# A gated block on one core: causal rows added by DVE, the self-attention shift on POOL, new engine lists

## The chip, the core and the metric

The kernel runs on one core of a Trainium2 chip. The metric is device time in microseconds (us) of one execution, as the median of several. The engines are PE (TensorE, matrix products), DVE (VectorE), ACT (ScalarE), POOL (GpSimd) and SP (SyncE, which here only issues DMAs). Each engine works through its own list of instructions in order and waits on semaphores for the others.

## The reference, cut to what matters

32 sequences of 64 tokens with 128 features go through a gated cross-attention, then a gated layer: self-attention with 16 heads of 64, and a mixture of 8 experts. Only the self-attention's softmax and its neighbours are touched in what they compute.

```python
x = x + tanh(g_xattn[0]) * xattn(layernorm(x), ctx, mask, ...)   # 16 heads of 8
# inside the second layer, h = layernorm(layernorm(x))
q, k, v = heads(h @ Wq), heads(h @ Wk), heads(h @ Wv)            # (B, 16, 64, 64)
q = l2norm(q) * q_scale
k = l2norm(k) * k_scale
logits = jnp.einsum('bhid,bhjd->bhij', q, k) * 10.0
logits = jnp.where(causal, logits, -1e9)
attn = jax.nn.softmax(logits, axis=-1)
out = jnp.einsum('bhij,bhjd->bhid', attn, v)                     # then @ Wo, layernorm,
moe = sum over 8 experts of gate * (gelu(h @ w1 + b1) @ w2 + b2) # then layernorm, gate, residual
```

## The kernel before

The 2048 tokens are 16 tiles of 128 tokens, two sequences each. The program has two phases.

The first phase takes the tiles through cross-attention and self-attention in a pipeline written out by hand. `body(t)` of each engine is called for t = 0 to 22; in call t an engine handles, for every lag k from 0 to 7, its share of tile t - k. `has(t, k)` says whether that tile exists. So in each call, here called a stage, up to eight tiles are in work at different steps, and the order of the blocks in `body` is the order in which the engine takes them. An engine that waits holds up all that stands behind it in its list.

Names begin with the step: `x_` is cross-attention, `a_` normalization and the projections of q, k and v, `b_` the self-attention's softmax and what follows, `g_` the gate of the experts. In cross-attention PE writes scores into `ps_s` (L887), DVE adds the mask row (L646) and takes the maximum (L655), POOL subtracts it (L388), ACT exponentiates (L498), PE turns the probabilities (L848), ACT copies them (L504), and PE weights the values (L972, L978). DVE then normalizes (L705, L707), PE multiplies by Wo (L988), and DVE makes `x1` (L614).

For self-attention PE projects q, k and v (L836 to L838), ACT squares q and k (L501, L521), DVE sums (L689, L622) and multiplies by the inverse norm (L701, L633). PE turns q and k through the one bank pair `ps_t` (L848) and ACT copies them out (L455 into `a_qT`, L468 into `a_kT`); POOL multiplies `a_qT` by the scale (L379). PE then writes the causal rows into `ps_s` as a product of an identity with `causal_r` (L930), and adds the scores onto them (L938). DVE takes the maximum out of `ps_s` (L680) and subtracts it, again out of `ps_s`, into `b_sh` (L682); ACT exponentiates (L512), DVE sums (L611) and inverts (L625), POOL divides (L375), PE turns, ACT copies (L485) and PE weights the values into `ps_s` (L962), which must wait until DVE has read the scores of the next tile out of it. ACT copies the result (L515), PE multiplies by Wo (L871), DVE normalizes it (L641), PE turns it (`b_turned`, L945), ACT scales it (`b_scaled`, L494), PE makes the gate logits (L953).

In the first stages ACT also rounds the weights (`high`, L445) and DVE subtracts the rounded from the whole (`low`, L604), at the ends of the lists of t = 1 to 5. SP loads the inputs of tile t + 2 when tile t's are used up; one semaphore `inputs_in` for each buffer counts the four transfers of a tile (x, context and two halves of the mask), so every reader waits for all four.

The second phase, 4 groups of 512 tokens through 8 experts, starts when the gates of all tiles are made; nothing in it is touched.

Of the kernel before, what the change touches and what calls it, by code (L numbers as in the profile page):

```python
# [12 lines left out]
P = 128  # L13
S = 64
# [21 lines left out]
def gated_block(nc, consts, x, ctx_in, mask, g_xattn, g_ffn, xwq, xbq, xwk, xbk, xwv, xbv, xwo, xbo,  # L36
# [21 lines left out]
    with ExitStack() as stack:  # L58
# [30 lines left out]
        ident_r = sb("ident_r", [P, P], F32R)  # L89
        causal_r = sb("causal_r", [P, C, S], F32R)  # L90
# [93 lines left out]
        def over(name, shape, dt=F32):  # L184
# [3 lines left out]
            for n in shape[1:]:  # L188
# [18 lines left out]
        inputs_in = [sem(f"inputs_in{p}") for p in range(2)]  # L207
# [9 lines left out]
                 "k_rnorm k_normed k_turned k_copied q_scaled v_projected v_copied b_scored b_maxed "  # L217
                 "b_shifted b_exped b_summed b_sum_inv b_probs b_probs_turned b_probs_copied b_weighted b_attended "
                 "b_out b_stats b_moments b_rstd b_normed b_turned b_scaled h_high h_low "
                 "g_projected g_biased g_maxed g_exped g_sum_inv g_done x_log_var a_log_var b_log_var "  # L220
                 "q_log k_log ").split()
# [18 lines left out]
        def done(eng, product, value, alone=False):  # L240

            if isinstance(value, int):
                if value > 0:
                    eng.wait_ge(s[product], min(value, TILES))
            elif alone:
                hold(eng, s[product], value)
            else:
                eng.wait_ge(s[product], value)  # L250

        def counts(eng, t, p, used):

            n = {k: t + 1 - k if isinstance(t, int) else eng.snap(t + (1 - k)) for k in used}
            return n, [(p + k) % 2 for k in range(7 + 1)]

        def run_tiles(eng, body):

            for t in range(TILES + LAGS - 1):
                body(t, t % 2, t)  # L260

        def inputs_of(eng, t, k, p):

            if isinstance(t, int):
                return 64 * ((t - k) // 2 + 1)
            return eng.snap(32 * t + (64 - 32 * (p + k)))

        def has(static, k):

            return static is None or 0 <= static - k < TILES  # L270
# [15 lines left out]
        def _(sp):  # L286
            def load(t, p):

                sp.dma_start(x_in[:, p, :], x_t[bass.ts(t, P)]).then_inc(inputs_in[p], 16)
                sp.dma_start(c_in[:, p, :], c_t[bass.ts(t, P)]).then_inc(inputs_in[p], 16)  # L290
                for h in range(2):
                    sp.dma_start(m_in[h * S:(h + 1) * S, p, :, :], m_t[:, bass.ts(t, 2), :]).then_inc(inputs_in[p], 16)


            sp.dma_start(cst[:, :], consts).then_inc(xw_in, 16)
            sp.dma_start(x_in[:, 0, :], x_t[0:P]).then_inc(inputs_in[0], 16)
            sp.dma_start(xw[:, 0, :], xwq).then_inc(xw_in, 16)
            sp.dma_start(xw[:, 2, :], xwv).then_inc(xw_in, 16)
            for h in range(2):
                sp.dma_start(m_in[h * S:(h + 1) * S, 0, :, :], m_t[:, 0:2, :]).then_inc(inputs_in[0], 16)  # L300
# [8 lines left out]
            load(1, 1)  # L309
# [5 lines left out]
            with sp.Fori(0, TILES // 2 - 1) as j:  # L315
                i = 2 * j
                for p in range(2):
# [35 lines left out]
        def _(pool):  # L353
# [3 lines left out]
            
            def body(t, p, static):
                n, at = counts(pool, t, p, (0, 1, 2, 3, 4, 5, 7))
                if has(static, 7):  # L360
                    done(pool, "b_scaled", n[7], alone=True)
                    pool.tensor_copy(h_hi[:, bass.ts(t - 7, P)], b_hT[:, :]).then_inc(s["h_high"], 1)
                if static == 1:
                    pool.wait_ge(setup_cols, 6)
                if has(static, 1):
                    hold(pool, inputs_in[at[1]], inputs_of(pool, t, 1, at[1]))
                    done(pool, "x1_made", n[3])
                    pool.tensor_tensor(x_keep[:, at[1], :], x_in[:, at[1], :], tg_bo[:, :], ALU.add).then_inc(s["x_biased"], 1)  # L368
                if has(static, 7):
                    done(pool, "h_high", n[7], alone=True)  # L370
# [6 lines left out]
                if has(static, 4):  # L377
# [3 lines left out]
                if has(static, 3):  # L381
                    done(pool, "a_scaled", n[3], alone=True)
# [3 lines left out]
                if has(static, 2):  # L386
# [3 lines left out]
                if static == 1:  # L390
                    pool.wait_ge(setup_cols, 4)
                if has(static, 1):
                    done(pool, "xk_copied", n[1])
                    pool.tensor_tensor(xk_m[:, :, :, :], xk_T[:, :, :].unsqueeze(2).to_broadcast([P, 2, C // 2, S]),
# [32 lines left out]
        def _(act):  # L427
# [19 lines left out]
            def body(t, p, static):  # L447
# [25 lines left out]
                if static == 1:  # L473
                    act.wait_ge(setup_cols, 1)
# [103 lines left out]
        def _(dve):  # L578
# [27 lines left out]
            def body(t, p, static):  # L606
# [90 lines left out]
                if static == 0:  # L697
                    tables()
# [396 lines left out]
```

## Time and profile before

| | |
|---|---|
| time, 3 runs | 552.74, 552.96 (median), 553.10 us |
| profiled execution | 552.41 us |
| its span, first to last instruction | 550.6 us |
| mean granted TensorE clock | 0.970 of full speed |
| PE busy, of the span | 87% |
| DVE busy | 79% |
| ACT busy | 68% |
| POOL busy | 31% |

The span lies inside the time: 1.8 us of the profiled execution's time are outside it. The stages fill the first 360 us or so of the span, the experts the rest. A busy share is a mean over both phases, and PE's is that of pipelined instructions that overlap.

### The profile page before, as it was taken

What the parts mean: (1) busy time and instruction counts of PE and PEld (TensorE: products, weight loads), DVE (VectorE), ACT (ScalarE), POOL (GpSimd) and SP (SyncE); (2) the same over time, 40 slices, a digit from 0 to 9 for tenths busy, and PEclk for the clock granted to TensorE, in tenths of its full rate; (3) what the DMA queues carried; (4) which work ended last, traced back from release to release, by engine and by line L of the source; (5) the groups of instructions that cost most, each with busy time, mean ns of one, the idle gap of its engine ahead of it and who ended that gap; (6) DMA issues with size and microseconds to landing.
All of it is one profiled execution on the core that took longest, in us unless ns stands there. A gap on an engine that the chain in (4) does not pass through costs nothing.

```text
span 550.6 us, 13244 instructions
## 1 busy us (share of the span) xinstructions
PE 480.9 (87%) x5095; PEld 392.8 (71%) x5095; DVE 435.0 (79%) x789; ACT 372.3 (68%) x657; POOL 170.9 (31%) x194
## 2 busy tenths in 40 slices
PE   3346668899999999999999886789999999999994
PEld 2234547788888888888887775658888888888882
DVE  1725897898889888898888855178888988988997
ACT  3426547578878878778786754387776777776772
POOL 2613416444664456644565314040000000000000
PEclk9998898899999999999999998799999999999997
DMA  7910000000000000000000000027100240040030
GB/s 205 316 48 15 16 3 15 14 3 17 17 16 16 1 18 15 18 13 5 2 3 1 2 3 1 1 49 148 57 2 0 59 115 0 18 153 0 0 76 19
DMA packets 20990, 20.41 MB, mean 37 GB/s; under 512 B 6485, under 2 KB 14354, under 8 KB 20930
## 3 DMA queue, kind: packets, MB, share of 16 engines
q1 hardware_dynamic: 20090, 19.28, 13.4%
q8 instruction: 37, 0.61, 0.4%
q0 software_dynamic: 128, 0.20, 0.2%
q10 hardware_dynamic: 720, 0.20, 0.2%
q14 instruction: 15, 0.12, 0.1%
HBM read 18.56 MB, written 1.11 MB: 36 GB/s over the span
## 4 chain that ended last, share of the span: by engine, by line
PE 76%; DVE 10%; ACT 7%; SPq 5%; issue 2%; DMA 1%; DVEq 0%; ACTq 0%
PE ps_t L848 11%; PE ps_q L836 8%; PE ps_q L838 8%; PE ps_q L837 8%; PE ps_y L871 5%; PE ps_t L836 4%; PE ps_t L837 4%; PE ps_t L838 4%; PE ps_s L938 3%; PE ps_s L962 3%; PE ps_s L837 3%; PE ps_s L838 3%; PE ps_s L836 3%; ACT a_kT L468 2%; PE ps_s L887 2%; PE ps_x L972 2%
## 5 line engine op out<-in xcount | busy, mean ns | idle before, releaser
L778 DVE TENSOR_TENSOR hid_lo<-hid,hid_hi 128x512 fp32r<-128x512 f32 x128 | 90.0, 706 | 19.9 <-ACT hid_hi L555 17.5
L547 ACT ACTIVATE hid<-ps_s,cols 128x512 f32<-128x512 f32 x64 | 44.0, 689 | 23.4 <-PE ps_s L838 21.1
L547 ACT ACTIVATE hid<-ps_t,cols 128x512 f32<-128x512 f32 x64 | 44.1, 689 | 21.5 <-PE ps_t L838 21.5
L836 PE MATMUL ps_q<-hid_hi,w_hi 128*128 128x512 f32 x128 | 50.9, 398 | 0.4 <-DVE hid_lo L778 0.3
L837 PE MATMUL ps_q<-hid_lo,w_hi 128*128 128x512 f32 x128 | 50.7, 396 | 0.0
L838 PE MATMUL ps_q<-hid_hi,w_lo 128*128 128x512 f32 x128 | 50.4, 394 | 0.0
L848 PE MATMUL ps_t<-cst,a_qk 128*128 128x128 f32 x256 | 36.0, 286 | 13.8 <-DVE a_qk L633 10.3
L416 POOL TENSOR_TENSOR y_v<-y_mv,eps 128x4 f32<-128x4 f32 x3 | 0.6, 200 | 145.8 <-DVE y_mv L748 145.8
L555 ACT CAST hid_hi<-hid 128x512 fp32r<-128x512 f32 x64 | 39.8, 622 | 5.7 <-ACT hid L547 0.4
L375 POOL TENSOR_TENSOR b_sh<-b_sh,b_rs 128x1024 f32<-128x1024 f32 x16 | 30.4, 1902 | 40.7 <-DVE b_rs L625 40.7
L848 PEld LDWEIGHTS ps_t<-cst,a_qk 128*128 128x128 f32 x256 | 29.4, 146 | 18.1 <-ACT a_qT L455 13.1
L368 POOL TENSOR_TENSOR x_keep<-x_in,tg_bo 128x128 f32<-128x128 f32 x16 | 9.9, 621 | 101.0 <-DVE x_all L614 93.3
L680 DVE TENSOR_REDUCE b_mx<-ps_s 128x16 f32<-128x1024 f32 x16 | 19.6, 1225 | 19.3 <-PE ps_s L938 19.3
L871 PE MATMUL ps_y<-wo_s,b_aT 128*128 128x128 f32 x256 | 33.0, 285 | 1.2 <-ACT b_aT L515 1.2
L521 ACT ACTIVATE a_sq<-ps_q 128x1024 f32<-128x1024 f32 x16 | 16.4, 1023 | 26.1 <-PE ps_q L838 26.1
L871 PEld LDWEIGHTS ps_y<-wo_s,b_aT 128*128 128x128 f32 x256 | 31.6, 201 | 1.5 <-issue 1.3
L379 POOL TENSOR_TENSOR a_qT<-a_qT,qk_scale 128x1024 f32<-128x1024 f32 x16 | 30.3, 1896 | 3.7 <-ACT a_qT L455 3.7
L388 POOL TENSOR_TENSOR x_sh<-x_sh,x_mx 128x1024 f32<-128x1024 f32 x16 | 30.4, 1902 | 3.2 <-DVE x_mx L655 3.2
L774 DVE CAST hid_hi<-hid 128x512 fp32r<-128x512 f32 x64 | 27.8, 435 | 2.0 <-ACT hid L547 1.6
L836 PEld LDWEIGHTS ps_q<-hid_hi,w_hi 128*128 128x128 f32 x128 | 24.0, 187 | 7.2 <-DVE hid_lo L778 1.6
L836 PE MATMUL ps_q<-wqkv_hi,a_hi 128*128 128x512 f32 x64 | 27.1, 424 | 1.3 <-DVE a_qk L701 1.3
L838 PEld LDWEIGHTS ps_q<-hid_hi,w_lo 128*128 128x128 f32 x128 | 24.0, 188 | 5.8
(185 smaller groups left out, 1394.7 us busy)
## 6 DMA issues: line engine op xcount, KB each, us to landing
gate_rows<-gates_dram SPq DMA_DIRECT2D x32, 256.0 KB, 6.6
w_whole<-in_L_ffn_w_dram SPq DMA_DIRECT2D x1, 2048.0 KB, 9.9
x_in<-in_x_dram SPq DMA_DIRECT2D x16, 64.0 KB, 1.8
m_in<-in_mask_BxSxS_if_dram SPq DMA_DIRECT2D x32, 32.0 KB, 2.2
c_in<-in_ctx_dram SPq DMA_DIRECT2D x15, 64.0 KB, 1.9
out_dram<-y_all SPq DMA_DIRECT2D x3, 256.0 KB, 2.4
wqkv_whole<-in_L_ffn_Wq_dram SPq DMA_DIRECT2D x1, 512.0 KB, 3.5
wqkv_whole<-in_L_ffn_Wk_dram SPq DMA_DIRECT2D x1, 512.0 KB, 4.4
```

The source lines that it names most:

```text
L375: pool.tensor_tensor(b_pn[:, :, :], b_p[:, :, :], b_rs[:, :].unsqueeze(2).to_broadcast([P, 2 * C, S]), ALU.mult).then_inc(s["b_probs"], 1)
L379: pool.tensor_tensor(a_qT[:, :, :], a_qT[:, :, :], qk_scale[:, :].unsqueeze(2).to_broadcast([P, C, P]), ALU.mult).then_inc(s["q_scaled"], 1)
L388: pool.tensor_tensor(x_sh[:, :, :], x_sh[:, :, :], x_mx[:, :].unsqueeze(2).to_broadcast([P, 2 * C, S]), ALU.subtract).then_inc(s["x_shifte ...
L547: act.activation(hid[:, k % RING, :], hid_bank(k), ACT.Gelu_apprx_tanh, bias=cols[:, ROW_B1 + k:ROW_B1 + k + 1]).then_inc(hid_done, 1)
L555: act.copy(hid_hi[:, k % RING, :], hid[:, k % RING, :]).then_inc(hi_act, 1)
L774: dve.tensor_copy(hid_hi[:, k % RING, :], hid[:, k % RING, :]).then_inc(hi_dve, 1)
L778: dve.tensor_tensor(hid_lo[:, k % RING, :], hid[:, k % RING, :], hid_hi[:, k % RING, :].bitcast(F32), ALU.subtract).then_inc(lo_done, 1)
L836: pe.matmul(o, l_hi, r_hi, start=start, stop=False)
L837: pe.matmul(o, l_hi, r_lo, start=False, stop=False)
L838: return pe.matmul(o, l_lo, r_hi, start=False, stop=stop)
L848: last = pe.transpose(ps_t[:, c // 4, (c % 4) * P:(c % 4 + 1) * P], of(c), ident)
L871: last = pe.matmul(ps_y[:, 0:D], b_aT[:, c, :, :].rearrange("p b q -> p (b q)"), wo_s[:, c, :], start=(c == 0), stop=(c == C - 1))
```

## The change

Five things are changed in the first phase.

1. PE's two causal products (L930) are gone, with the tiles they read and the two copies that made these. The scores are written with `start=True`. DVE adds the causal rows while it takes the scores out of `ps_s` into `b_sh` (`b_causal`), and takes the maximum from `b_sh` in SBUF.
2. The subtraction of the maximum is POOL's, in place in `b_sh`, behind the cross-attention's subtraction.
3. PE's weighting into `ps_s` waits for `b_causal` (the first DVE pass) and `b_probs_copied`, where it waited for the second pass.
4. The lists are reordered. ACT: v's copy ahead of k's squares, the exponential of the gate behind these, `a_hT` (`a_scaled`) ahead of k's copy `a_kT`, `b_scaled` ahead of `b_pT` and of the cross-attention's exponential, `b_attended` ahead of the self-attention's exponential. DVE: `gates` between the cross-attention's mask and its maximum, `b_gl` behind q's sums, and, with the lags renamed, the weights' `low` ahead of the cross-attention's `x_sum_inv`. ACT's `high` stands, for the same reason, ahead of `a_rstd`. PE: `b_turned` ahead of `b_probs_turned`. POOL: the masks of cross-attention's q and k, the mask's bias and `x_keep` behind the two subtractions.
5. `inputs_in` becomes three semaphores, for x, context and mask; SP's loop is written out and waits for `x_biased` alone.

Shifting a block from the end of `body(t)` with lag k to the beginning of `body(t + 1)` with lag k + 1 leaves its place in the engine's sequence as it was; where the diff only does that (v's and k's projections on PE, for one), nothing moves, apart from what stands at the ends of the lists.

```diff
 # DVE
-                    dve.tensor_reduce(b_mx[:, :], b_log, AX_X, ALU.max).then_inc(s["b_maxed"], 1)
-                    done(dve, "b_maxed", n[4])
-                    dve.tensor_tensor(b_sh[:, :, :], b_log, b_mx[:, :].unsqueeze(2).to_broadcast([P, 2 * C, S]),
-                                      ALU.subtract).then_inc(s["b_shifted"], 1)
+                    dve.tensor_tensor(b_sh[:, :, :], b_log, causal.unsqueeze(1).to_broadcast([P, 2 * C, S]),
+                                      ALU.add).then_inc(s["b_causal"], 1)
+                    done(dve, "b_causal", n[4])
+                    dve.tensor_reduce(b_mx[:, :], b_sh[:, :, :], AX_X, ALU.max).then_inc(s["b_maxed"], 1)
...
-                    dve.tensor_copy(ident_r[:, :], ident).then_inc(setup_late, 1)
-                    dve.tensor_copy(causal_r[:, :, :], causal.unsqueeze(1).to_broadcast([P, C, S])).then_inc(setup_late, 1)
 # POOL, behind the cross-attention's subtraction and ahead of h_hi
+                if has(t, 4):
+                    done(pool, "b_maxed", n[4])
+                    pool.tensor_tensor(b_sh[:, :, :], b_sh[:, :, :], b_mx[:, :].unsqueeze(2).to_broadcast([P, 2 * C, S]),
+                                       ALU.subtract).then_inc(s["b_shifted"], 1)
 # PE
-                    for i in range(2):
-                        pe.matmul(ps_s[:, i, :], ident_r[:, :], causal_r[:, :, :].rearrange("p c k -> p (c k)"),
-                                  start=True, stop=True)
...
-                                                     a_kT[h * S:(h + 1) * S, c, b * S:(b + 1) * S], start=False, stop=True,
-                                                     skip_group_check=True)
+                                                     a_kT[h * S:(h + 1) * S, c, b * S:(b + 1) * S], start=True, stop=True)
...
-                if has(static, 5):
-                    done(pe, "b_shifted", n[4], alone=True)
+                if has(t, 5):
+                    done(pe, "b_causal", n[4])
+                    done(pe, "b_probs_copied", n[5])
 # ACT
+                if has(t, 3):
+                    done(act, "a_turned", n[3])
+                    act.activation(a_hT[:, :], ps_y[:, 0:P], ACT.Identity, scale=cols[:, ROW_G:ROW_G + 1],
+                                   bias=cols[:, ROW_B:ROW_B + 1]).then_inc(s["a_scaled"], 1)
                 if has(t, 4):
                     done(act, "k_turned", n[4])
                     act.copy(flat(a_kT), flat(ps_t)).then_inc(s["k_copied"], 1)
 # SP
-                    sp.wait_ge(s["x_biased"], i + (p + 1))
-                    sp.wait_ge(s["x_turned"], i + (p + 1))
-                    load(i + (p + 2), p)
+                sp.wait_ge(s["x_biased"], t + 1)
+                load(t + 2)
 # the waits for the inputs
-        inputs_in = [sem(f"inputs_in{p}") for p in range(2)]
+        x_ins, c_ins, m_ins = ([sem(f"{n}{p}") for p in range(2)] for n in ("x_ins", "c_ins", "m_ins"))
...
-                    dve.wait_ge(inputs_in[at[0]], inputs_of(dve, t, 0, at[0]))
+                    landed(dve, x_ins, t)
```

## Rows read from the trace of the kernel before

**Rows 1.** DVE in order of time: start us, duration us, instruction, [idle before, releaser].
```profile
114.93 1.23 DVE L701 TENSOR_TENSOR a_qk<-ps_q,a_r 128x1024 f32<-128x1024 f32 x1 [0.30 <-ACT a_r L509]
...
288.40 1.23 DVE L701 TENSOR_TENSOR a_qk<-ps_q,a_r 128x1024 f32<-128x1024 f32 x1 [0.56 <-ACT a_r L509]
```

**Rows 2.** The chain that ended last, in order of time.
```profile
158.62 1.02 ACT a_kT L468
```

**Rows 3.** PE in order of time, one steady stage.
```profile
157.55 1.04 PE L848 MATMUL ps_t<-cst,a_qk 128*128 128x128 f32 x8
158.42 0.27 PE L905 MATMUL ps_y<-cst,a_n 128*128 128x128 f32 x1
...
159.69 1.09 PE L848 MATMUL ps_t<-cst,b_sh 128*128 128x128 f32 x8
160.53 0.71 PE L930 MATMUL ps_s<-causal_r,ident_r 128*128 128x512 f32 x2
161.17 1.16 PE L938 MATMUL ps_s<-a_kT,a_qT 64*64 64x64 f32 x64
...
164.15 1.09 PE L848 MATMUL ps_t<-cst,x_sh 128*128 128x128 f32 x8
165.17 1.16 PE L962 MATMUL ps_s<-b_pT,a_v 64*64 64x64 f32 x64
```

**Rows 4.** ACT in order of time, the same stage.
```profile
154.12 1.01 ACT L524 COPY a_v<-ps_t 128x1024 f32<-128x1024 f32 x1
...
159.53 0.46 ACT L471 ACTIVATE a_hT<-ps_y,cols 128x128 f32<-128x128 f32 x1
...
163.05 1.05 ACT L498 ACTIVATE x_sh<-x_sh 128x1024 f32<-128x1024 f32 x1
```

**Rows 5.** Costliest groups: line engine operation | busy us, mean ns | idle before.
```profile
L680 DVE TENSOR_REDUCE b_mx<-ps_s 128x16 f32<-128x1024 f32 x16 | 19.6, 1225 | 19.3 <-PE ps_s L938 19.3
```

**Rows 6.** POOL in order of time, the same stage.
```profile
157.58 1.90 POOL L379 TENSOR_TENSOR a_qT<-a_qT,qk_scale 128x1024 f32<-128x1024 f32 x1
...
160.84 1.90 POOL L388 TENSOR_TENSOR x_sh<-x_sh,x_mx 128x1024 f32<-128x1024 f32 x1
```

**Rows 7.** DVE in order of time, the same stage.
```profile
157.24 0.46 DVE L637 TENSOR_SCALAR a_n<-x_all,a_mv,a_ln 128x128 f32<-128x128 f32 x1
...
158.12 1.28 DVE L646 TENSOR_TENSOR x_sh<-ps_s,x_bias 128x512 f32<-128x512 f32 x2
...
166.28 0.34 DVE L695 TENSOR_SCALAR x_n<-x_in,x_mv,x_ln 128x128 f32<-128x128 f32 x1
```

**Rows 8.** DVE and POOL in order of time, first tiles.
```profile
18.20 3.44 DVE L604 TENSOR_TENSOR wqkv_lo<-wqkv_whole,wqkv_hi 128x3072 fp32r<-128x3072 f32 x1
...
18.85 3.10 POOL L368 TENSOR_TENSOR x_keep<-x_in,tg_bo 128x128 f32<-128x128 f32 x1
...
62.03 1.78 DVE L637 TENSOR_SCALAR a_n<-x_all,a_mv,a_ln 128x128 f32<-128x128 f32 x1
...
61.84 1.90 POOL L379 TENSOR_TENSOR a_qT<-a_qT,qk_scale 128x1024 f32<-128x1024 f32 x1 [3.72 <-ACT a_qT L455]
```

**Rows 9.** Loading and first tiles: DVE, POOL, ACT, SyncE queue and landing of x_in.
```profile
30.55 0.29 DVE L658 BATCH_NORM_STATS2 x_stat<-x_in 128x6 f32<-128x128 f32 x1 [6.07 <-DMA m_in<-in_mask_BxSxS_if_dram]
...
43.31 1.22 DVE L655 TENSOR_REDUCE x_mx<-x_sh 128x16 f32<-128x1024 f32 x1
...
46.66 1.90 POOL L388 TENSOR_TENSOR x_sh<-x_sh,x_mx 128x1024 f32<-128x1024 f32 x1
...
41.34 3.68 ACT L445 CAST w_hi<-w_whole 128x2048 fp32r<-128x2048 f32 x2
...
18.69 7.21 SPq L289 DMA_DIRECT2D x_in<-in_x_dram  x1
...
DMA to landing us min/median/max: 1.7/1.8/10.8
```

**Rows 10.** PE in order of time, last tile of self-attention.
```profile
339.20 1.67 PE L962 MATMUL ps_s<-b_pT,a_v 64*64 64x64 f32 x64 [1.35 <-DVE b_sh L682]
```

More of the change, by code:

```diff
@@ L238, in hold, with done, landed, places @@
                 eng.sem_inc(passed, 1)
[L240 to L270, printed above, removed]
+        def done(eng, product, value):
+            if value > 0:
+                eng.wait_ge(s[product], min(value, TILES))
+        def landed(eng, sems, tile, each=1):
+            eng.wait_ge(sems[tile % 2], 16 * each * (tile // 2 + 1))
+        def places(t):
+            return {k: t + 1 - k for k in range(8)}, [(t + k) % 2 for k in range(LAGS)]
+        def has(t, k):
+            return 0 <= t - k < TILES
         def hid_bank(k):
@@ L355, in _, with body @@
                 pool.dma_start(tile[:, :], v.partition_broadcast(P)).then_inc(bcast_in, 16)
[L358 to L370, printed above, removed]
+            def body(t):
+                n, at = places(t)
+                if has(t, 2):
+                    landed(pool, m_ins, t - 2, 2)
+                    pool.tensor_scalar(x_bias[:, at[2], :, :], m_in[:, at[2], :, :], 0.0, NEVER_X, ALU.is_equal,
+                                       ALU.mult).then_inc(s["x_mask_biased"], 1)
+                    done(pool, "xq_copied", n[2])
+                    pool.tensor_tensor(xq_m[:, :, :, :], xq_T[:, :, :].unsqueeze(2).to_broadcast([P, 2, 2, S]),
+                                       par_mask.unsqueeze(1).unsqueeze(3).to_broadcast([P, 2, 2, S]),
+                                       ALU.mult).then_inc(s["xq_masked"], 1)
+                if has(t, 7):
+                    done(pool, "h_high", n[7])
@@ L374, in body @@
+                if t == 2:
+                    pool.wait_ge(setup_cols, 6)
+                if has(t, 2):
+                    landed(pool, x_ins, t - 2)
+                    pool.tensor_tensor(x_keep[:, at[2], :], x_in[:, at[2], :], tg_bo[:, :], ALU.add).then_inc(s["x_biased"], 1)
+                if has(t, 5):
                     done(pool, "b_sum_inv", n[5])
@@ L380, in body @@
                                        ALU.mult).then_inc(s["q_scaled"], 1)
-                if has(static, 3):
-                    done(pool, "a_scaled", n[3], alone=True)
+                if has(t, 3):
+                    done(pool, "a_scaled", n[3])
                     pool.tensor_copy(a_hi[:, at[3], :], a_hT[:, :]).then_inc(s["a_high"], 1)
@@ L889, in body @@
                     last.then_inc(s["x_scored"], 1)
-                if has(static, 1):
-                    hold(pe, inputs_in[at[1]], inputs_of(pe, t, 1, at[1]))
-                    done(pe, "x1_made", n[3], alone=True)
+                if has(t, 1):
+                    landed(pe, c_ins, t - 1)
+                    done(pe, "x1_made", n[3])
                     done(pe, "x_normed", n[1])
@@ L965, in body @@
                     last.then_inc(s["b_weighted"], 1)
-                if has(static, 2):
-                    done(pe, "xv_masked", n[1], alone=True)
+                if has(t, 2):
+                    done(pe, "xv_masked", n[1])
                     done(pe, "x_probs_copied", n[2])
@@ L980, in body @@
                     last.then_inc(s["x_weighted"], 1)
-                if has(static, 4):
-                    project(ps_t, 2, at[4]).then_inc(s["v_projected"], 1)
-                if has(static, 3):
-                    done(pe, "q_normed", n[3])
-                    project(ps_q, 1, at[3]).then_inc(s["k_projected"], 1)
-                if has(static, 2):
-                    done(pe, "x_attended", n[2])
-                    pe.matmul(ps_x[:, P:2 * P], x_aT[:, :], xwT[:, 3, :], start=True, stop=True).then_inc(s["x_out"], 1)
-            run_tiles(pe, body)
+            for t in range(TILES + LAGS - 1):
+                body(t)
             LAG = 3
```

324 lines of the change are left out of this document (161 added, 163 removed).

## The prediction

> **What bounds the kernel now.** I read the cores' spans first, then the chain of work that ended last, then the timelines of the four engines over one stage, and last those of the first and last stages. The profiled execution took 552.41 us, 0.55 below the median of the runs; the sum is made against 552.41 and 0.55 is added at its end.
>
> The reader is to see that the middle of the first phase is a clockwork. DVE's multiplication of q recurs every (288.40 - 114.93) / 10 = 17.35 us [rows 1], ten times without change. Something closes a loop of that length, and a change is worth what it takes out of that loop, up to the next longest one. In the chain the loop is PE, from work to work, with one step of another engine: ACT's copy of k [rows 2]. In PE's timeline k's transposes start at 157.55, the copy follows, and the transposes of the probabilities start at 159.69, when it has ended [rows 2, 3]. Behind them stand the causal product, the scores, and at 164.15 the transposes of cross-attention, which wait for ACT's exponential, done at 163.05 + 1.05 = 164.10 [rows 3, 4]. DVE is not far behind: it waits for the scores 1.2 us a tile, 19.3 in 16 [rows 5], and little elsewhere, so PE alone cannot become much faster than DVE lets it.
>
> **The change part by part: loop A, through PE and k's copy.**
> Removed: from the probabilities' transposes to the scores now takes 161.17 - 159.69 = 1.48 [rows 3]. Without the causal product the transposes are followed by a product in 64x64 tiles directly. Such a change of shape has its cost: eight transposes take 158.42 - 157.55 = 0.87 ahead of another transpose, and 165.17 - 164.15 = 1.02 ahead of a tiled product [rows 3]. So 1.48 becomes 1.02, a gain of 0.46; were the change of shape free, it would be 0.64, the whole gap from 160.53 to 161.17. The Trainium skill, TensorEngine Tiling (Array Packing), Key Properties, says that a change of tiling mode drains the engine, by which the 0.46 and not the 0.64 would hold; the two pairs of rows agree with it.
> Moved back: `a_hT` now goes ahead of k's copy on ACT. It can't start before PE's transpose of `a_n` ends, 158.42 + 0.27 = 158.69, and takes 0.46, of which some 0.1 overlaps with its successor [rows 3, 4]. k's copy then starts at about 159.1 and not at 158.62 [rows 2]: a loss of 0.47. Below, it would be nothing if the transpose came early; above, 0.6.
> Moved forward: v's copy now ends at 154.12 + 1.01 = 155.13 [rows 4] and the squares of k stand ahead of it; ahead of them it is done a microsecond sooner. How far q's transposes follow is bounded by nothing and 0.9; PE has the output projection ahead of them, so I take 0.15. PE's `b_turned` goes into the time in which PE now waits for k's copy, 0.07; and its way over ACT (`b_scaled`) no longer holds up the cross-attention's exponential, 0.07 until PE's own queue is the bound.
> Loop A: 17.35 - 0.46 + 0.47 - 0.15 - 0.07 - 0.07 = 17.07. Nearly all of the causal product's gain is handed back to `a_hT`.
>
> **Loop B, through cross-attention's softmax.** Mask and maximum on DVE, subtraction on POOL, exponential on ACT, transposes and projections on PE, k's norm, and back to DVE. POOL's subtraction ends at 160.84 + 1.90 = 162.74 [rows 6], but the exponential starts at 163.05 [rows 4], because ACT waits for `b_turned` ahead of it. With the new order it starts at once: 0.31 gained.
> Against it, `gates` moves between mask and maximum. Here lies a contention of DVE and POOL, shown by two rows. `a_n` takes 0.46 in the steady stages [rows 7] but 1.78 at 62.03, just until POOL's scaling of q, 61.84 + 1.90 = 63.74, has ended; and POOL's `x_keep` at 18.85 takes 3.10, until DVE's subtraction of the weights, 18.20 + 3.44 = 21.64, has ended [rows 8]. Some DVE operations (`a_n`, `x_n`, `gates`, which scale a tile in SBUF, and the weights' `low`) and POOL's shut each other out. The Trainium skill, GPSIMD Engine Reference, Key points, says the same of DVE instructions that use two ports or have two SBUF inputs; by it the causal addition, with one input in PSUM, would be free of this. In the stage, the mask ends at 158.12 + 1.28 = 159.40 and POOL's scaling at 157.58 + 1.90 = 159.48 [rows 6, 7]: `gates` waits 0.1 and takes 0.1, so 0.2 is lost (nothing, if DVE comes 0.1 later; 0.35 if earlier). B: 17.35 - 0.31 + 0.2 = 17.24, or 17.04 without the loss. Since DVE's chain also comes earlier by the earlier copy of q, I take 17.1 for the stage: 0.25 gained, with bounds of none and 0.4. There are 11 such stages, the ten of rows 1 and the next: 2.75 us.
>
> **The new operations.** DVE's two passes stay two passes: the maximum out of PSUM costs 1.225 [rows 5], the addition out of PSUM with a broadcast operand is of the kind of the multiplication at 114.93, 1.23 [rows 1], the maximum from SBUF that at 43.31, 1.22 [rows 9]. POOL gets a subtraction of 1.90 [rows 6] a stage. Queued behind it on POOL are `h_hi`, the bias and the masked q and k; PE needs these some 3 us after they would be done, by the same stage's rows an estimate. ACT's exponential comes 1.9 later, less what the moves in front return, and DVE's sums, which need it, stand behind three other operations: hidden, with about 0.6 to spare. If that cover goes, each stage pays the excess. `x_n` on DVE, at 166.28 [rows 7], meets this subtraction, which I expect at about 164.6 to 166.5, and may be shut out for 0.3; q's multiplication behind it has about as much to spare.
>
> **The first stages.** `x_stat` of the third tile waits until 30.55 for the mask halves [rows 9]. With a semaphore of its own it goes when x has landed, 18.69 + 10.8 = 29.5: 1.0 gained. ACT's two casts, 3.68 at 41.34 [rows 9], stand on the way from the first tile's `a_rstd` to `a_hT`; they now run while ACT waits for that. What comes next is the second tile's subtraction: its maximum is ready at 43.31 + 1.22 = 44.53, yet it starts at 46.66, behind `a_lo` [rows 9]. So 2.1 of the 3.68 are gained. Lost: the masked q and k on POOL now fall where DVE subtracts the weights, which is shut out until they end, and `x_n` behind the new subtraction; up to about 1 us in each of two stages, nothing if they miss each other. I take 1.0. Net 1.0 + 2.1 - 1.0 = 2.1, bounds 0 and 3.7. The two copies dropped in stage 1 are not on the way, as the wait at 30.55 follows.
>
> **The last stages.** With few tiles left PE waits. The weighting at 339.20 idles 1.35 for DVE's second pass [rows 10]; it is now released by the first, one pass of 1.22 sooner. Three stages lose 0.46 of causal product each, one pays 0.47 to `a_hT`. Against these the last tile's exponential comes 1.9 later. I take 1.3 gained, bounds -0.7 and 2.5.
>
> The sum: 552.41 - 2.75 - 2.1 - 1.3 = 546.26, and with 0.55, 546.8 us. The experts' phase is the same work, begun sooner.
>
> **The rivals.**
> More than that: `gates` and the weights' `low` miss POOL, and the stage comes to 16.95. Then 0.4 x 11 + 3.5 + 2.2 = 10.1 are gained: 542.9. For it: B's 0.31 is measured. Against: A's loss by `a_hT` rests on its own rows. 0.22.
> The change does not do what it says: the causal product was on the chain, but `a_hT` gives its time back and `gates` holds B, so the stage stays at 17.3; the first stages lose in contention what they gain. With 0.05 x 11 and 0.5 at the end, 551.9. 0.13.
> Slower: POOL's new subtraction holds `x_n` for its full 1.90 in every stage. Then q's multiplication, the sums and `x1` behind it on DVE come late, after a reserve of 0.3 or so, and the stage grows by about 1.0: 552.96 + 11 - 3.4 = 560.6. It decides from a hold of about 1.0 us, where the loop over DVE passes 17.35 by more than the 3.4 us of the ends, 0.31 a stage. For it: the 1.78 at 62.03 [rows 8]. Against: `x_n` comes late in the subtraction, by my estimate. 0.13.
> The forecast itself: 0.52.
>
> **The numbers.** A difference of 0.2%, 1.1 us, is about what a measurement of this kernel can tell from no change. Faster: 0.52 + 0.22 + 0.06 of the third case = 0.80. Same: 0.05 + 0.02 = 0.07. Slower: 0.02 of the third and 0.11 of the last, 0.13. The range: the forecast's bounds reach from 542 to 551; with half of the larger gain and of the third case, 541.5 to 551.5.
>
> **What would show it.** The recurrence of DVE's multiplication of q: 17.1, with no L930. ACT's copy of k some 0.5 later against its transposes. The exponential of cross-attention within 0.1 of POOL's subtraction. `x_n` and `gates` lengthened only by tenths. `x_stat` of the third tile at 29.5; q's first multiplication 3 earlier. Wrong it would be if `x_n`, `gates` or `low` show 1 us and more in each stage, if DVE waits for the self-attention's exponential, or if the recurrence falls below 17.0.

## The result, and the profile after

The kernel after takes 544.42 us in the median (542.38 to 546.72), beside 552.85 for the kernel before: a ratio of 0.986, with a 95% interval from 0.984 to 0.988. Run once more beside the last three experiments it took 545.24 (542.77 to 547.06), a ratio of 0.988 (0.985 to 0.991). The forecast was 546.8, so the sign and the range held. The sum had 6.15 gained; 8.4 came the first time, 6.3 the second. Of the 2.1 between the two, 1.3 are the kernel before, whose median was 552.85 beside the first and 551.53 beside the second.

The page of the kernel after: the span, the busy time of the engines, the clock that PE was granted, and the two groups that are new.

```profile
span 540.6 us, 13075 instructions
...
PE 467.7 (87%) x5063; PEld 383.0 (71%) x5063; DVE 437.5 (81%) x787; ACT 374.0 (69%) x657; POOL 202.2 (37%) x210
...
PEclk9999989999999999999999999699999999999997
...
L382 POOL TENSOR_TENSOR b_sh<-b_sh,b_mx 128x1024 f32<-128x1024 f32 x16 | 30.5, 1905 | 41.6 <-DVE b_mx L669 41.6
...
L666 DVE TENSOR_TENSOR b_sh<-ps_s,cst 128x1024 f32<-128x1024 f32 x16 | 19.6, 1224 | 15.8 <-PE ps_s L925 15.8
```

PE has 13 us less work than before, POOL 31 more. DVE's wait for the self-attention scores went from 19.3 [rows 5] to 15.8. The timeline of DVE shows its multiplication of q at the first, the fourth and the fourteenth tile, and at the last two.

```profile
49.44 1.23 DVE L686 TENSOR_TENSOR a_qk<-ps_q,a_r 128x1024 f32<-128x1024 f32 x1 [0.37 <-ACT a_r L507]
...
109.75 1.22 DVE L686 TENSOR_TENSOR a_qk<-ps_q,a_r 128x1024 f32<-128x1024 f32 x1
...
280.38 1.23 DVE L686 TENSOR_TENSOR a_qk<-ps_q,a_r 128x1024 f32<-128x1024 f32 x1 [0.35 <-ACT a_r L507]
...
297.41 1.22 DVE L686 TENSOR_TENSOR a_qk<-ps_q,a_r 128x1024 f32<-128x1024 f32 x1 [0.35 <-ACT a_r L507]
...
314.45 1.23 DVE L686 TENSOR_TENSOR a_qk<-ps_q,a_r 128x1024 f32<-128x1024 f32 x1 [0.35 <-ACT a_r L507]
```

The recurrence is (280.38 - 109.75) / 10 = 17.06 us, where it was 17.35 [rows 1]. One steady stage of the kernel after, PE and then ACT in order of time:

```profile
168.62 1.06 PE L829 MATMUL ps_t<-cst,a_qk 128*128 128x128 f32 x8
...
171.25 1.09 PE L829 MATMUL ps_t<-cst,b_sh 128*128 128x128 f32 x8 [0.45 <-ACT a_kT L469]
172.27 1.16 PE L925 MATMUL ps_s<-a_kT,a_qT 64*64 64x64 f32 x64
...
175.02 1.07 PE L829 MATMUL ps_t<-cst,x_sh 128*128 128x128 f32 x8
```

```profile
169.84 0.46 ACT L465 ACTIVATE a_hT<-ps_y,cols 128x128 f32<-128x128 f32 x1 [0.62 <-PE ps_y L894]
170.19 1.00 ACT L469 COPY a_kT<-ps_t 128x1024 f32<-128x1024 f32 x1
...
173.79 1.06 ACT L496 ACTIVATE x_sh<-x_sh 128x1024 f32<-128x1024 f32 x1
```

POOL and DVE in the same stage:

```profile
171.86 1.91 POOL L378 TENSOR_TENSOR x_sh<-x_sh,x_mx 128x1024 f32<-128x1024 f32 x1 [0.45 <-DVE x_mx L648]
176.06 1.91 POOL L382 TENSOR_TENSOR b_sh<-b_sh,b_mx 128x1024 f32<-128x1024 f32 x1 [2.30 <-DVE b_mx L669]
```

```profile
170.35 0.30 DVE L645 TENSOR_SCALAR gates<-b_ge,b_gr 128x8 f32<-128x8 f32 x1
170.57 1.21 DVE L648 TENSOR_REDUCE x_mx<-x_sh 128x16 f32<-128x1024 f32 x1
...
173.50 1.23 DVE L666 TENSOR_TENSOR b_sh<-ps_s,cst 128x1024 f32<-128x1024 f32 x1 [0.70 <-PE ps_s L925]
...
177.54 0.50 DVE L680 TENSOR_SCALAR x_n<-x_in,x_mv,x_ln 128x128 f32<-128x128 f32 x1
```

Here the prediction's steps can be followed one by one. From the probabilities' transposes to the scores it takes 172.27 - 171.25 = 1.02, as the sum had it. k's copy starts 170.19 - 168.62 = 1.57 after the start of its transposes, 1.07 before [rows 2, 3]: 0.50 later, behind `a_hT`. The exponential of cross-attention starts at 173.79, when POOL's subtraction has ended (171.86 + 1.91 = 173.77). `gates` and `x_n` are longer by tenths. PE waits once a stage, 0.45, for k's copy.

The gain by thirds of the first phase, from the same marks (the multiplication of q at the fourth and the fifteenth tile, and as the start of the experts ACT's first `hid`), in the profiled execution of the kernel before and in two of the kernel after:

```
                                 before   after  again   gain: after  again  forecast
start to the 4th q               114.93  109.75  111.85         5.18   3.08      2.1
4th q to the 15th, 11 stages     190.77  187.66  187.38         3.11   3.39      2.75
15th q to the experts             54.42   52.75   55.60         1.67  -1.18      1.3
sum                              360.12  350.16  354.83         9.96   5.29      6.15
```

These are single executions: the one shown of the kernel after is the fastest of its four, the second the slowest of its six.

### The profile page after: what moved, and what is told of

It is laid out like the page before. It is cut to its first block, busy times and chain, and to the rows that moved or that the text cites. A ratio compares the mean times of both kernels' runs of the same rounds, so it can differ in the third digit from the quotient of the medians.

```text
span 540.6 us, 13075 instructions
## 1 busy us (share of the span) xinstructions
PE 467.7 (87%) x5063; PEld 383.0 (71%) x5063; DVE 437.5 (81%) x787; ACT 374.0 (69%) x657; POOL 202.2 (37%) x210
## 4 chain that ended last, share of the span: by engine, by line
PE 71%; DVE 12%; ACT 8%; SPq 3%; DMA 2%; issue 2%; POOL 1%; DVEq 0%; ACTq 0%
PE ps_t L829 11%; PE ps_q L817 8%; PE ps_q L819 8%; PE ps_q L818 8%; PE ps_t L817 4%; PE ps_y L860 4%; PE ps_t L819 4%; PE ps_t L818 4%; PE ps_s L925 3%; PE ps_s L945 3%; PE ps_s L818 3%; PE ps_s L819 3%; PE ps_s L817 3%; ACT a_kT L469 3%; PE ps_s L876 2%; DMA x_in<-in_x_dram 2%
## 5 line engine op out<-in xcount | busy, mean ns | idle before, releaser
L382 POOL TENSOR_TENSOR b_sh<-b_sh,b_mx 128x1024 f32<-128x1024 f32 x16 | 30.5, 1905 | 41.6 <-DVE b_mx L669 41.6
L829 PE MATMUL ps_t<-cst,a_qk 128*128 128x128 f32 x256 | 34.5, 279 | 6.1 <-DVE a_qk L623 6.1
L666 DVE TENSOR_TENSOR b_sh<-ps_s,cst 128x1024 f32<-128x1024 f32 x16 | 19.6, 1224 | 15.8 <-PE ps_s L925 15.8
L818 PEld LDWEIGHTS ps_q<-hid_lo,w_hi 128*128 128x128 f32 x128 | 24.0, 188 | 5.5
```

The source lines that it names most:

```text
L382: pool.tensor_tensor(b_sh[:, :, :], b_sh[:, :, :], b_mx[:, :].unsqueeze(2).to_broadcast([P, 2 * C, S]), ALU.subtract).then_inc(s["b_shifte ...
L818: pe.matmul(o, l_hi, r_lo, start=False, stop=False)
L829: last = pe.transpose(ps_t[:, c // 4, (c % 4) * P:(c % 4 + 1) * P], of(c), ident)
```

## The experiments

Each was timed with the kernel before on the same chip (its median is 552.02 beside `causal_alone`, `lists_alone`, `k_copy_first` and `casts_behind`, the one shown; 551.79 beside `sub_on_dve`, `gates_later`, `sub_late` and `k_halves`; 551.53 beside the last four to be run). "Period" is the recurrence of DVE's multiplication of q in the steady stages; "first q" is its first start. Two executions of the same kernel (`after`, `after_again`) differ by 0.03 in the period and by 1.2 in the first q.

```
kernel                 median (range) us, runs      ratio to before, 95%     period  first q
before                 552.02 (549.12-553.46), 23   1                         17.35    52.63
after                  544.42 (542.38-546.72), 4    0.986 (0.984-0.988)       17.06    49.44
causal_alone           549.11 (546.09-551.53), 12   0.994 (0.992-0.997)       17.09    52.91
lists_alone            549.99 (546.10-553.00), 12   0.996 (0.993-0.999)       17.49    49.73
k_copy_first           544.94 (541.57-547.07), 6    0.989 (0.986-0.991)       17.05    48.94
casts_behind           546.83 (546.01-549.21), 6    0.992 (0.990-0.995)       17.04    52.30
sub_on_dve             562.44 (560.98-563.74), 4    1.019 (1.016-1.022)       18.49    50.09
gates_later            546.38 (545.72-549.71), 7    0.993 (0.990-0.995)       17.46    49.38
sub_late               554.64 (551.62-555.36), 7    1.005 (1.003-1.008)       17.93    49.42
k_halves               542.32 (539.52-543.05), 6    0.982 (0.980-0.985)       16.97    49.99
halves_gates_between   539.24 (538.49-541.25), 5    0.978 (0.975-0.981)       16.87    50.16
causal_sub_early       546.04 (544.58-549.14), 6    0.991 (0.988-0.994)       17.10    53.43
inputs_together        543.65 (543.51-547.79), 7    0.986 (0.984-0.989)       17.06    50.79
after_again            545.24 (542.77-547.06), 6    0.988 (0.985-0.991)       17.03    50.67
```

**The two halves of the change.** `causal_alone` is the kernel before with the new score path and POOL's subtraction at the end of its stage; `lists_alone` is the kernel after with the old score path.

```diff
-  pe.matmul(ps_s[:, i, :], ident_r[:, :], causal_r..., start=True, stop=True)
-  dve.tensor_reduce(b_mx, b_log, max);  dve.tensor_tensor(b_sh, b_log, b_mx, subtract)
+  dve.tensor_tensor(b_sh, b_log, causal, add);  dve.tensor_reduce(b_mx, b_sh, max)
+  pool.tensor_tensor(b_sh, b_sh, b_mx, subtract)        # behind x_bias, at the end of the stage
```

> The kernel before with the causal edit alone: no causal product on PE, DVE adds the causal rows and takes the maximum from SBUF, POOL subtracts it behind its other work of the stage, the weighting is released by the addition; every list otherwise as before. Theory (causal product and lists both matter, the product through the loop over PE): that loop comes to 17.35 - 0.46 = 16.9, the loop over cross-attention's softmax without the wait for b_turned to 17.04, and x_n may be held by POOL's subtraction for up to 0.4; the period of DVE's multiplication of q becomes 17.0 to 17.2, and the time 549 (547.5 to 551). Rival 1 (the lists bring it all): the period stays at 17.3 and the time at 552. Rival 2 (POOL's new subtraction shuts x_n out with no list to protect it): period above 17.5, time above 555.

> The kernel after with its lists, semaphores and lags, but with the causal product back on PE, the maximum and the subtraction back on DVE out of PSUM, nothing new on POOL. Theory: a_hT ahead of k's copy costs 0.47 and the other moves give 0.29 back, so the period of DVE's multiplication of q is 17.5, up from 17.35, some 2 us lost in 14 stages; the first stages gain about 3 (first multiplication of q at 49.4 instead of 52.6); the time is 552 (550.5 to 553.5). Rival (the lists bring it all): period 17.1, time 545 to 546.

Measured: periods of 17.09 and 17.49, as the theory had both. So in the steady stage the causal edit alone gains 0.26 of the 0.29, and the lists alone cost 0.14. The lists bring the first stages: the first multiplication of q comes at 49.73 with them, at 52.91 without. Their time, 549.99, is below the range that was expected, 2 below its middle: the fourth multiplication of q came at 109.91, 5.0 earlier than before, where 3 were expected. In `causal_alone` POOL's subtraction holds `x_n` (1.13 to 1.14 instead of 0.34), which leads to the next question.

**What closes the loop at 17.1.** `causal_sub_early` puts POOL's subtraction ahead of the masked k and q in `causal_alone`; `k_copy_first` puts `a_hT` behind k's copy in the kernel after.

```diff
 causal_sub_early              |  k_copy_first (ACT)
   pool: x_sh - x_mx           |  -  act a_hT <- ps_y
 + pool: b_sh - b_mx           |     act a_kT <- ps_t
   pool: xk_m, xq_m, x_bias    |  +  act a_hT <- ps_y
 - pool: b_sh - b_mx           |  (b_turned, b_hT: behind the probabilities' transposes, copy)
```

> The kernel before with the causal edit alone (causal_alone), but POOL's new subtraction directly behind cross-attention's and ahead of the masked k and q. Theory (in causal_alone the period of 17.09 is set by x_n, which POOL's subtraction holds to 1.13): x_n falls to 0.7 or less, q's multiplication starts when a_r is there, 0.4 earlier, and the period comes to 16.75 to 16.9; time 545 to 547 against 549 for causal_alone. Rival (something else closes the loop at 17.09): period 17.0 to 17.1, time 549.

> The kernel after with a_hT behind k's copy on ACT again, and with it b_turned behind the transposes of the probabilities on PE and its scaling behind the copy of the probabilities on ACT. Theory 1 (the prediction's: a_hT gives back nearly all of the causal product's gain, in the loop over PE): that loop comes to 16.6 and the period falls to what the loop over the softmax allows, 16.8 to 16.9; time 541.5 to 542.5. Theory 2 (a_hT also stands in the loop over the softmax, through a_hi, a_lo and then POOL's subtraction for cross-attention): the subtraction starts 0.2 or more later, the period is 17.1 to 17.3, and the time 544.5 to 547.5.

Measured: 17.10 and 17.05. `x_n` fell to 0.49 and the period did not move, so it was not the bound: my theory on `causal_sub_early` fell. Its time is 3 lower than that of `causal_alone`, but not through the steady stages: the two profiled executions are level at the last multiplication of q (318.57 and 318.53) and part behind it, where the clock from 344 to 352 us was 1.00 in the one and 0.59 and 0.56 in the other. What does close the loop there stands in its chain, behind k's copy (start, duration; a piece of a chain begins where the one before it ends):

```profile
175.05 0.37 ACT a_hT L473
...
175.84 0.46 POOL a_lo L383
176.30 1.88 POOL x_sh L386
```

In `k_copy_first` k's copy is free of `a_hT` and the period did not move either: the theory that `a_hT` also stands in the loop over the softmax was the nearer one, its period a little too long. POOL in one stage of it:

```profile
170.25 0.29 POOL L373 CAST a_hi<-a_hT 128x128 fp32r<-128x128 f32 x1 [0.54 <-ACT a_hT L468]
170.62 0.46 POOL L375 TENSOR_TENSOR a_lo<-a_hT,a_hi 128x128 fp32r<-128x128 f32 x1
171.04 1.90 POOL L378 TENSOR_TENSOR x_sh<-x_sh,x_mx 128x1024 f32<-128x1024 f32 x1
```

and PE in the same stage:

```profile
174.09 1.09 PE L829 MATMUL ps_t<-cst,x_sh 128*128 128x128 f32 x8 [0.20 <-ACT x_sh L496]
```

POOL waits for `a_hT`, its subtraction for cross-attention stands directly behind `a_lo`, and PE now waits for the exponential. With `a_hT` behind k's copy the loop runs over `a_hi`, `a_lo` and POOL, as in `causal_sub_early`; with `a_hT` ahead, over k's copy, where the chain of the kernel after goes from `a_hT` to `a_kT` and on to PE. The periods are 17.05 and 17.03 to 17.06, so one order is as good as the other.

**Work put back or moved.** `sub_on_dve` gives the subtraction to DVE as a third pass; `sub_late` moves POOL's subtraction to where `x_n` is due; `gates_later` puts `gates` back behind the maximum, one operation later than it stood before.

```diff
 sub_on_dve:   - pool b_sh - b_mx            + dve b_sh - b_mx, behind the maximum
 sub_late:     - pool b_sh - b_mx, behind x_sh - x_mx   + the same, behind the next stage's x_keep
 gates_later:  - dve gates, ahead of x_mx    + dve gates, behind x_mx, x_stat and x_mv
```

> The kernel after, with the subtraction of the self-attention maximum as a third pass of DVE (from SBUF, right behind the maximum) and not on POOL. Theory (without the causal product DVE and the loop through it are the next bound, so that work given to POOL is what makes the change pay): the sums of q's squares start 1.0 later, and the period of DVE's multiplication of q goes from 17.07 to 18.0; with some 15 stages the time is 559 (556 to 561), slower than before. Rival (DVE has 0.86 of idle time a stage, which hides most of the pass): period 17.3 to 17.4, time 548 to 549.

> The kernel after, with POOL's new subtraction behind x_keep of the next stage instead of directly behind cross-attention's subtraction, so that it starts when x_n is due. Theory (the rival 'slower' of the prediction, its mechanism real, and POOL's order alone what keeps it off): x_n takes 1.7 and not 0.50, the multiplication of q follows it, the period is 18.4 (18 to 18.6) and the time 563 (557 to 566). Rival (x_n has enough to spare): x_n is long, but the period stays below 17.3 and the time below 548.

> The kernel after, with gates behind the maximum and the statistics of x on DVE, as before, so that the maximum of cross-attention and POOL's subtraction come 0.2 earlier. Theory (the loop over PE and k's copy sets the period now; PE waits 0.45 a stage for k's copy and nowhere else): period 17.05 to 17.07, time as after, 543.5 to 545.5. Rival (the prediction's: the loop over the softmax is the longer one, and gates costs it 0.2): period 16.9, time 541.5 to 542.5.

`sub_on_dve` costs more than its theory: 18.49, and 562.44 us, above the 556 to 561 expected. DVE and POOL in one stage:

```profile
165.59 1.91 DVE L667 TENSOR_TENSOR b_sh<-b_sh,b_mx 128x1024 f32<-128x1024 f32 x1
```

```profile
165.38 1.04 POOL L355 TENSOR_TENSOR xk_m<-xk_T,half_mask 128x512 f32<-128x512 f32 x1
166.38 1.45 POOL L362 TENSOR_TENSOR x_keep<-x_in,tg_bo 128x128 f32<-128x128 f32 x1
```

The pass took 1.91, and from the end of POOL's `xk_m` at 166.42 to its own at 167.50 are 1.1; POOL's `x_keep`, 0.47 in the kernel after, lasted until 0.3 after DVE's end. From these times each waited for the other. The causal addition, which reads PSUM, took 1.21 to 1.23 in every run, also while POOL was at work: at 173.50 in the kernel after, where POOL's subtraction ran until 173.77. The Trainium skill, GPSIMD Engine Reference, Key points, names DVE instructions with two SBUF inputs among those that contend with POOL; the 1.91 and the 1.23 agree with it.

`sub_late` is the prediction's slower rival made real, and it is slower than the kernel before, by 0.5%. DVE and POOL:

```profile
163.56 1.66 DVE L680 TENSOR_SCALAR x_n<-x_in,x_mv,x_ln 128x128 f32<-128x128 f32 x1
```

```profile
163.24 1.90 POOL L365 TENSOR_TENSOR b_sh<-b_sh,b_mx 128x1024 f32<-128x1024 f32 x1
```

`x_n` ends when POOL ends, and of its 1.66 - 0.50 = 1.16 of added hold 17.93 - 17.06 = 0.87 a stage are lost, where the expectation had 1.3. So its 554.64 us are below the 557 to 566 expected.

`gates_later` went by neither theory: 17.46. DVE and POOL:

```profile
173.15 1.68 DVE L653 TENSOR_SCALAR gates<-b_ge,b_gr 128x8 f32<-128x8 f32 x1
```

```profile
172.90 1.90 POOL L378 TENSOR_TENSOR x_sh<-x_sh,x_mx 128x1024 f32<-128x1024 f32 x1 [0.36 <-DVE x_mx L645]
```

An operation on 8 columns, issued 0.25 after POOL's subtraction has begun, takes 1.68 us and ends with it (174.83 and 174.80). In the kernel before, where it stood one operation earlier and POOL's subtraction began behind `a_lo`, at 160.84 [rows 6], it got in ahead by 0.07:

```profile
160.77 0.22 DVE L661 TENSOR_SCALAR gates<-b_ge,b_gr 128x8 f32<-128x8 f32 x1
```

So the place ahead of the maximum, which I had booked as a cost of 0.2, saves 0.4 against the one behind it in the kernel after, where POOL no longer waits for `a_lo`. What `gates` would cost at exactly its old place there was not run.

**The loop broken.** `k_halves` copies k in two halves, one PSUM bank each, so that PE's first four transposes of the probabilities need only the first; `halves_gates_between` puts `gates` between DVE's causal addition and maximum besides.

```diff
-  act.copy(a_kT, ps_t).then_inc(k_copied)
+  act.copy(a_kT[0:512], ps_t bank 0).then_inc(k_half);  act.copy(a_kT[512:], ps_t bank 1).then_inc(k_copied)
   PE, transposes of the probabilities:
-  wait k_copied;  c = 0..7
+  wait k_half;  c = 0..3;  wait k_copied;  c = 4..7
   halves_gates_between, DVE:
-  gates, x_mx, ..., b_sh + causal, b_mx
+  x_mx, ..., b_sh + causal, gates, b_mx
```

> The kernel after, with ACT's copy of k in two halves of 512 columns, one PSUM bank each; PE's first four transposes of the probabilities wait for the first half alone. Theory (the loop over PE and k's copy sets the period): PE's wait of 0.45 goes, the loop comes to 16.6, and cross-attention's exponential (0.2 behind) bounds the stage at 16.8 to 16.9; time 541 to 542. Rival (DVE's own chain sets the period): period 17.0 to 17.1, time 544 to 545; were the two halves to cost ACT 0.3 more than the whole, 17.2 and 546.

> The kernel with k's copy in two halves, and besides gates on DVE between the causal addition and the maximum, where POOL has ended cross-attention's subtraction and not yet begun the self-attention's. Theory (gates is short wherever POOL is idle, and in k_halves the loop over the softmax sets the period, through cross-attention's maximum, which gates holds up by 0.2): gates takes 0.2 to 0.25, PE's wait of 0.33 for cross-attention's exponential shrinks, the period is 16.8 instead of 16.97, and the time 2 to 3 below that of k_halves, 539.5 to 541. Rival (DVE's chain from the sums of q's squares to k's norm sets it): period 16.95 to 17.05, time 542 to 543.

Measured: 16.97 and 16.87. The first lies between its theory and its rival, the second a little above its theory. PE, and then ACT, in one stage of `k_halves`:

```profile
171.45 0.27 PE L913 MATMUL ps_y<-cst,b_n 128*128 128x128 f32 x1
171.75 1.15 PE L832 MATMUL ps_t<-cst,b_sh 128*128 128x128 f32 x8
```

```profile
171.12 0.58 ACT L469 COPY a_kT<-ps_t 128x512 f32<-128x512 f32 x1
171.58 0.60 ACT L470 COPY a_kT<-ps_t 128x512 f32<-128x512 f32 x1
...
174.72 1.06 ACT L497 ACTIVATE x_sh<-x_sh 128x1024 f32<-128x1024 f32 x1 [0.33 <-POOL x_sh L378]
```

PE goes from `b_n` to the probabilities without a wait, when the first half is copied (171.70), and the next wait of the stage is now ACT's, for POOL's subtraction. The chain of `k_halves` runs over DVE and POOL, with `gates` on it:

```profile
171.36 0.22 DVE gates L646
...
172.78 1.91 POOL x_sh L378
```

So DVE's maximum is what `gates` holds up, and the second edit pays. In `halves_gates_between` `gates` takes 0.22 and is off that way, since POOL is idle there:

```profile
172.88 1.23 DVE L664 TENSOR_TENSOR b_sh<-ps_s,cst 128x1024 f32<-128x1024 f32 x1 [0.27 <-PE ps_s L930]
174.03 0.22 DVE L668 TENSOR_SCALAR gates<-b_ge,b_gr 128x8 f32<-128x8 f32 x1
174.16 1.21 DVE L671 TENSOR_REDUCE b_mx<-b_sh 128x16 f32<-128x1024 f32 x1
```

It is the fastest of all, 539.24 beside 545.24 for the kernel after on the same chip. Its chain in this stage names PE alone; over 160 to 290 us POOL's subtraction for cross-attention has 5.9% of the chain, beside 10.3% in `k_halves`. So there PE's own work and the loop over the softmax are about level, and a further gain would have to shorten both.

**The first stages.** `casts_behind` puts ACT's casts of the second half of w1 and of w2 back behind `a_rstd`; `inputs_together` makes whoever waits for x, context or mask wait for all three; `after_again` is the kernel after unchanged.

```diff
 casts_behind (ACT)                    |  inputs_together
   a_ln, a_rstd of tile t - 3          |  - wait x_ins   (or c_ins, or m_ins)
 + high(w1, 2nd half), high(w2, 1st)   |  + wait x_ins, c_ins and m_ins
 - the same, at the end of the stage   |
 + high(w2, 2nd half), one stage later |
```

> The kernel after with ACT's casts of the second half of w1 and of w2 behind a_rstd of the same stage, as before, and not at the stage's end ahead of the next tile's work. Theory (the prediction's term): 2.1 of the two casts' 3.68 come back on the way, the first multiplication of q is at 51.5 instead of 49.4, and the time 546.5. Rival 1: something else holds the first stages, and nothing is lost (544.4). Rival 2: the whole 3.7 comes back, 548.

> The kernel after, where whoever waits for x, the context or the mask of a tile waits for all three, as before. Theory 1 (the prediction's term): the statistics of the third tile's x start at 30.5 instead of 29.6, the first multiplication of q 0.9 to 1.0 later, and the time is 1.0 above the kernel after. Theory 2 (a microsecond there is mostly lost again ahead of the first projection): the first multiplication of q at most 0.4 later, the time within 0.5 of the kernel after.

> The kernel after once more, unchanged, beside the three others. If the sum of its parts is right, the period is 17.06 to 17.07 again, the first multiplication of q at 49.4 to 49.8, and the time 543.5 to 545; the profiled execution of the first run, 542.38, was then at the lower end of its own spread, and the gain to account for is nearer 8 than 10.

The casts are worth 52.30 - 49.44 = 2.9 at the first multiplication of q, 2.7 of them after the start of `x_stat`, where the theory had 2.1, and a third cast, at 58.87, another 1.1 in the next stage, 20.18 long instead of 19.05. ACT and DVE in `casts_behind`:

```profile
40.56 3.68 ACT L428 CAST w_hi<-w_whole 128x2048 fp32r<-128x2048 f32 x2
...
58.87 1.88 ACT L428 CAST w_hi<-w_whole 128x2048 fp32r<-128x2048 f32 x1
```

```profile
61.24 1.23 DVE L623 TENSOR_TENSOR a_qk<-ps_q,a_r 128x1024 f32<-128x1024 f32 x1 [1.74 <-ACT a_r L455]
```

By its time `inputs_together` can't be told from the kernel after. In its execution x landed at 18.68 + 11.6 = 30.28 and `x_stat` began at 30.97, so the shared wait costs 0.7; but in `after_again`, with a semaphore of its own, x was issued later and `x_stat` began at 30.85, 1.24 later than in the first execution of the same kernel. Theory 2 held that such a delay is mostly lost again. It is not: the first multiplication of q follows the start of `x_stat` by 19.83 in `after`, by 19.82 in `after_again` and by 19.82 in `inputs_together`. So `after_again` missed what was expected of its first q, 49.4 to 49.8, with 50.67; its time, 545.24, is just above the 545 expected.

## Why the prediction was right, and which term was mis-sized

**The steady stage** was right in size: 0.28 and 0.31 a stage where 0.25 was forecast, 3.11 and 3.39 for 11 stages where it had 2.75. Its steps hold too, as read above: PE is bound by k's copy, and `a_hT` ahead of it gives most of the causal product's gain back. What the runs add is why neither order of the two is better: behind k's copy `a_hT` delays POOL instead. Loop A at 17.07 met the 17.06 and 17.03 closer than its working allows: 1.02 and the 0.50 of `a_hT` were read from rows and came, while the 0.15 for q's transposes was chosen between bounds of nothing and 0.9, so the hundredths are luck. Loop B, forecast between 17.04 and 17.24, is not the longer one, since PE does not wait for the exponential and `gates` is held by tenths only.

**The first stages** were the term of the wrong size: 2.1 was forecast, with 3.7 as its upper bound, and 5.18 and 3.08 came. Of the two parts that I had priced, the casts' 2.1 came: from the start of `x_stat` to the first multiplication of q it was 22.08 before, 19.83 and 19.82 after, 2.25 less. The 1.0 for the semaphore of x came in one execution only: `x_stat` began at 30.55 before [rows 9], at 29.61 and 30.85 after, 0.94 earlier and 0.30 later, since the moment at which x was issued differed. The shared wait itself cost 0.7 in `inputs_together`.

Left out was what the three stages from the first multiplication of q to the fourth gained. They took 19.80, 22.20 and 20.30 before, 19.05, 22.11 and 19.15 in the first execution after, 19.06, 22.98 and 19.14 in the second: 1.99 and 1.12 less. In the first of the three stands the third cast, which I had not counted and which costs 1.1 in `casts_behind`. The 1.15 of the last of the three are for the most part not the change's. In the kernel before the clock was 0.57 from 104 to 108 us, and k's transposes took 1.94, where a steady stage has 1.04 [rows 3]:

```profile
104.27 1.94 PE L848 MATMUL ps_t<-cst,a_qk 128*128 128x128 f32 x8 [1.85 <-DVE a_qk L633]
```

The clock was granted in full in that stage in `causal_alone`, which has the old lists, and in `lists_alone`, which has the old score path; they took 19.16 and 19.45. So either half alone shows most of the gain, 1.14 and 0.85, which two halves of it can't both do; what the two share is the clock. As an estimate from these times, some 0.85 of the 1.15 are the clock and 0.3 the causal edit, as in a steady stage. Why the middle stage took 0.87 longer in the second execution was not traced.

The lock-outs that I had booked at 1.0 are there, as these rows of DVE in the kernel after show, but smaller than what came back:

```profile
50.58 2.28 DVE L589 TENSOR_TENSOR w_lo<-w_whole,w_hi 128x2048 fp32r<-128x2048 f32 x1
...
58.40 1.78 DVE L627 TENSOR_SCALAR a_n<-x_all,a_mv,a_ln 128x128 f32<-128x128 f32 x1
...
69.63 2.94 DVE L589 TENSOR_TENSOR w_lo<-w_whole,w_hi 128x2048 fp32r<-128x2048 f32 x1
```

The subtraction at 50.58 is as long as the shortest before, 2.28; the one at 69.63 is 0.66 longer, and `a_n` is held as it was [rows 8].

**The last stages** were forecast at 1.3 and gave 1.67 in one execution and -1.18 in the other, of the same kernel. The stage after the last tile of cross-attention took 17.04 in the first and 19.61 in the second. Busy times in stretches of 4 us, with the granted clock in the column before the last two, of the first:

```profile
304.00:308.00 4.00, 1.76 (x12) 1.36 (x13) 3.11 (x5) 2.81 (x6) 3.81 (x4) 1.00 0.01 2
308.00:312.00 4.00, 4.00 (x108) 3.48 (x110) 1.97 (x2) 1.51 (x3) 0.00 (x0) 1.00 0.02 6
```

and of the second:

```profile
308.00:312.00 4.00, 3.03 (x30) 2.31 (x33) 0.95 (x1) 2.17 (x4) 1.61 (x3) 0.56 0.01 4
312.00:316.00 4.00, 4.00 (x68) 3.38 (x60) 2.44 (x2) 0.62 (x2) 0.00 (x0) 0.58 0.01 4
```

The work is the same; the clock was granted in full in one and was mostly at the lower of its two levels in the other, after the same stretch in which PE waits for the last tiles; at the lower level the causal scores took 1.99 where they take 1.16. The kernel before shows 0.61 in 316 to 320, so its 18.84 for that stage is part clock as well. Whether the change gains 1.3 there can't be settled from these executions. The same fall is in the slowest execution of `inputs_together`, 547.79 beside a median of 543.65: 0.63 and 0.52 from 308 to 316 us, and 19.82 for the stage. It is one reason why the times of one kernel scatter by some 4 us.

**The rivals.** "Does not do what it says" is out by the period: it forecast 17.3, and 17.06 and 17.03 came. "Slower" was a real mechanism with a real price (`sub_late`); what kept it off is the place of POOL's subtraction in its list. "More", 542.9, named `gates` and the weights' `low` missing POOL, with a stage of 16.95 and 3.5 for the first stages. The stage was not so short and `low` was held, so its mechanism did not come true, though the first 544.42 lies nearer to it than to the forecast; the second, 545.24, lies nearer to the forecast.

## What to carry to other kernels

Where two loops of nearly equal length share a stage, an edit that shortens one pays only down to the other, and here swapping two operations between them paid nothing; look for what breaks both, here a copy in two halves, so that its reader can start on the first. Before an operation is given to POOL, list which of DVE's operations shut it out while it will run, those that scale a tile or combine two in SBUF: one on 8 columns, issued in its shadow, took longer than one on 1024 (1.68 and 1.22). Count every instance of a step that is moved: the third cast was worth 1.1 beside 2.7 for the first two. And before a gain between two single executions is put down to a change, compare the granted clock of each stretch: here 0.85 in one stage and 2.6 in another were the clock.

## What the runs showed of the hardware

In these runs DVE's operations that scale a tile in SBUF, started behind a POOL operation, ended with it, whatever their own size: `gates` 0.22 or 1.68, `x_n` 0.34 or 1.66. It works both ways: POOL's `x_keep` went from 0.47 to 1.45 beside DVE's subtraction of two SBUF operands. The causal addition out of PSUM showed none of it, nor did the sums of q's squares from SBUF, which took 1.22 at 176.14, under POOL's subtraction of 176.06 to 177.97.

PE's granted clock in one and the same stretch of one kernel was 1.00 in one execution and 0.56 in another, worth 19.61 - 17.04 = 2.6 us. And the load of x that the first tiles wait for was issued at 17.94 in one execution and at 19.47 in another.
